# A gated delta-rule block on one core: v's projection split about the first scores, the gate's about the third, fewer copies of TensorE's loop, loads reordered

**Trace summary.** One profiled execution on the slowest core, in us unless ns is written; L12 is line 12 of the kernel. 1 busy time (PEld: TensorE's weight loads), 2 busy tenths in 40 slices (PEclk: granted clock), 3 DMA queues, 4 the chain that ended last, 5 costly groups with the idle time before them and its releaser, 6 DMA issues.

```text
span 2705.2 us, 224996 instructions
## 1 busy us (share of the span) xinstructions
PE 2298.0 (85%) x102472; PEld 1742.0 (64%) x102472; DVE 1605.1 (59%) x3940; ACT 1629.6 (60%) x3048; POOL 459.2 (17%) x555
## 2 busy tenths in 40 slices
PE   4778878988888898888889888888988888888875
PEld 2466656666666666666667666666666666666664
DVE  2455356655666665566666556666655666665543
ACT  2555445666666666666666666666665666666544
POOL 1011111111111111111111111111211111121110
PEclk8789789999999999999999999999999999999887
DMA  3334443455555445555544555554445555444541
GB/s 76 84 102 109 112 124 102 123 141 141 146 131 139 117 123 136 142 144 140 138 118 123 133 138 142 144 136 121 122 134 137 140 144 134 130 120 121 134 121 49
DMA packets 692946, 339.10 MB, mean 125 GB/s; under 512 B 551794, under 2 KB 651728, under 8 KB 692816
## 3 DMA queue, kind: packets, MB, share of 16 engines
q1 hardware_dynamic: 692816, 337.67, 47.1%
HBM read 35.57 MB, written 16.78 MB: 19 GB/s over the span
## 4 chain that ended last, share of the span: by engine, by line
PE 77%; issue 10%; DVE 7%; DMA 4%; ACT 1%; SPq 0%; DVEq 0%; ACTq 0%
PE bank L562 14%; PE bank L716 10%; PE bank L695 9%; PE bank L687 9%; PE bank L707 6%; PE bank L585 4%; PE bank L699 4%; PE bank L667 4%; PE bank L614 4%; DMA uq_a<-uqv 4%; PE bank L569 2%; PE bank L629 2%; DVE uqv L1253 2%; PE bank L594 2%; PE bank L579 2%
## 5 line engine op out<-in xcount | busy, mean ns | idle before, releaser
L469 POOL TENSOR_TENSOR state<-moved,edge 128x512 f32<-128x512 f32 x252 | 292.6, 1161 | 1891.5 <-DVE moved L1069 1891.5
L834 ACT ACTIVATE parts<-bank,cf 128x256 f32<-128x256 f32 x512 | 215.1, 471 | 363.6 <-DVE o_col L1063 358.0
L695 PE MATMUL bank<-parts,w_now 32*32 32x64 f32 x16512 | 414.5, 221 | 5.7 <-DMA w_now<-w_row 2.9
L562 PE MATMUL bank<-x_col,w_kqv 128*128 128x512 f32 x768 | 376.3, 634 | 37.1 <-issue 36.4
L699 PE MATMUL bank<-aq_now,delta 32*32 32x16 f32 x16512 | 398.4, 178 | 5.2 <-issue 5.2
L699 PEld LDWEIGHTS bank<-aq_now,delta 32*32 32x32 f32 x16512 | 386.5, 109 | 2.1 <-issue 2.1
L695 PEld LDWEIGHTS bank<-parts,w_now 32*32 32x32 f32 x16512 | 373.4, 110 | 18.1 <-issue 5.9
L716 PE MATMUL bank<-uq_now,s_now 32*32 32x24 f32 x32768 | 360.3, 188 | 18.7 <-issue 18.6
L716 PEld LDWEIGHTS bank<-uq_now,s_now 32*32 32x32 f32 x32768 | 334.1, 106 | 29.5 <-issue 23.0
L1063 DVE TENSOR_TENSOR o_col<-qs,bank 128x64 f32<-128x64 f32 x512 | 89.7, 217 | 431.6 <-PE bank L699 427.8
L1092 DVE COPY_PREDICATED aq<-ci,bank 128x128 f32<-128x128 int32 x256 | 77.1, 301 | 434.2 <-PE bank L687 358.7
(11 more groups left out here) (99 smaller groups left out, 3801.6 us busy)
## 6 DMA issues: line engine op xcount, KB each, us to landing
s_now<-state SPq DMA_DIRECT2D x256, 256.0 KB, 2.7
uq_now<-uqv SPq DMA_DIRECT2D x256, 192.0 KB, 2.6
t_now<-t_t SPq DMA_DIRECT2D x256, 128.0 KB
w_now<-w_row SPq DMA_DIRECT2D x256, 128.0 KB
uq_a<-uqv SPq DMA_DIRECT2D x64, 384.0 KB
low<-uqv SPq DMA_DIRECT2D x64, 384.0 KB
x_col<-in_xt_dram SPq DMA_DIRECT2D x32, 512.0 KB, 3.7
w_a<-w_col SPq DMA_DIRECT2D x64, 256.0 KB
```

Source lines behind the costliest of these rows:

```text
L469: pool.tensor_tensor(state[:, qc, :, :, :].rearrange("p m b v -> p (m b) v"), moved[m % 2][:, :, :, :].rearrange("p m b v -> p (m b) v"), ...
L562: mm = pe.matmul(ps[:, :], w_kqv[:, a, w, f * P:(f + 1) * P], x_col[:, a, :], start=a == 0, stop=a == KT - 1)
L695: pe.matmul(ds_bank[quarter(h), m, :, :].rearrange("p b v -> p (b v)"), w_now[quarter(h), m, :], parts[quarter(h), m, :, :].rearrange("p b ...
L834: act.activation(parts[:, :, b, :], p2_bank, ACT.Copy, scale=cf[:, C_TAKE + b:C_TAKE + b + 1])
```

**Old kernel.**

| | before |
|---|---|
| time, median of 3 runs (lowest to highest) | 2699.11 us (2698.57 to 2700.31) |
| the profiled execution: its own time / its span | 2707.01 us / 2705.2 us |
| granted TensorE clock, mean over the span | 0.94 |
| TensorE matmul busy | 2298.0 us (85%) |
| ScalarE / VectorE busy | 1629.6 us (60%) / 1605.1 us (59%) |
| GpSimd busy | 459.2 us (17%) |
| DMA | 339.10 MB, mean 125 GB/s |
| instruction DMA (queues q8 and q14) | 0.72 MB and 0.70 MB |

**Reference program.**

```python
q = silu(x @ Wq); k = l2norm(silu(x @ Wk)); v = silu(x @ Wv)        # by head
log_f = log_sigmoid(x @ Wf1 @ Wf2); beta = sigmoid(x @ Wbeta) * 2
k_ = -beta * k
# two steps for each token: (g, a, b, k, v, q) =
#   (log_f, k_ * exp(log_f), k, 0, 0, 0)  and  (0, k_, k, k, v, q)
S = exp(g)[..., None] * S + a[..., None] * (b . S) + k[..., None] * v   # S: 32x32 for each head
o = q . S                                                           # at every second step
y = o * sigmoid(x @ Wog1 @ Wog2)
y = rmsnorm_by_head(y) * norm_w
x = layernorm(x + y @ Wo)
x = layernorm(x + x @ W.T + b + x @ (up_aux @ (lora_up @ (lora_down @ down_aux))))
```

**Change tried.**

- Slots 0 and 1: `dense0` is cut into v's first and second half of 128 columns, `dense1` into the gate and the small projection. The first part of each now stands before the first pair of scores of its slot, the second between the pairs. The same holds ahead of the loop.
- TensorE's groups: 0 and 1 are written out, 2 to G-3 are the loop, two are written out at the end, five bodies in place of seven. The other engines' loops stay.
- Loads: the first x_col, then the small weights, wk, wq and constants under a semaphore of their own (`early_in`), on which TensorE and ScalarE begin; the rest behind them. The low-rank chain moves from TensorE's start to behind dense stages 2, 3 and 4 of the first filling group, in PSUM banks 0 to 2. The waits on `set_up` move to where they are needed.

```diff
@@ -208,6 +208,7 @@
                 return psum[3 + i - 2]
             return psum[5 + AT[(stage, i)] % RING]
 
+        early_in = signal("early_in", 0)
         weights_in = signal("weights_in", 0)
         lora_step = signal("lora_step", 0)
         lora_copied = signal("lora_copied", 0)
@@ -315,29 +316,32 @@
 
         block = ctx.enter_context(nc.Block())
 
-        loads = [(w_kqv[:, :, 0, :], wk.rearrange("(a p) n -> p a n", p=P)),
-                 (w_kqv[:, :, 1, :], wq.rearrange("(a p) n -> p a n", p=P)),
-                 (w_kqv[:, :, 2, :], wv.rearrange("(a p) n -> p a n", p=P)),
-                 (w_small[:, :, 0:HD], wf1.rearrange("(a p) n -> p a n", p=P)),
+        early = [(w_small[:, :, 0:HD], wf1.rearrange("(a p) n -> p a n", p=P)),
                  (w_small[:, :, HD:2 * HD], wog1.rearrange("(a p) n -> p a n", p=P)),
                  (w_small[:, :, 2 * HD:SMALL], wbeta.rearrange("(a p) n -> p a n", p=P)),
+                 (w_kqv[:, :, 0, :], wk.rearrange("(a p) n -> p a n", p=P)),
+                 (w_kqv[:, :, 1, :], wq.rearrange("(a p) n -> p a n", p=P)),
                  (w_second[0:HD, :], wf2), (w_second[HD:2 * HD, :], wog2),
                  (w_second[2 * HD:SMALL, :], const_f[2 * HD:SMALL, C_EXPAND:C_EXPAND + D]),
+                 (cf[:, :], const_f[:, 0:C_LOAD])]
+        loads = [(lora_d, lora_down_t), (lora_u, lora_up_t), (aux_d, down_aux), (aux_u, up_aux_t),
+                 (w_kqv[:, :, 2, :], wv.rearrange("(a p) n -> p a n", p=P)),
                  (w_out[:, :, :], wo.rearrange("(a p) n -> p a n", p=P)),
                  (w_ffn[:, :, :], ffn_wt.rearrange("(a p) n -> p a n", p=P)),
                  (bias_row[:, :], ffn_b.rearrange("(a n) -> a n", a=1).to_broadcast([P, D])),
-                 (norm_col[:, :], norm_w),
-                 (cf[:, :], const_f[:, 0:C_LOAD]), (ci[:, :], const_i),
-                 (lora_d, lora_down_t), (lora_u, lora_up_t), (aux_d, down_aux), (aux_u, up_aux_t)]
+                 (norm_col[:, :], norm_w), (ci[:, :], const_i)]
         n_weights = 16 * len(loads)
 
         @block.sync
         def _(sp):
             first, second, third = (sp.alloc_register(f"count{i}") for i in range(3))
+            xt_view = xt.rearrange("(a p) t -> p a t", p=P)
+            sp.dma_start(x_col[:, :, :], xt_view[:, :, 0:TOK]).then_inc(x_col_in.handle, 16)
+            for dst, src in early:
+                sp.dma_start(dst, src).then_inc(early_in.handle, 16)
             for dst, src in loads:
                 sp.dma_start(dst, src).then_inc(weights_in.handle, 16)
 
-            xt_view = xt.rearrange("(a p) t -> p a t", p=P)
             rows = x.rearrange("g t d -> (g t) d").rearrange("(n p) d -> p n d", p=P)
             out_rows = out.rearrange("g t d -> (g t) d").rearrange("(n p) d -> p n d", p=P)
 
@@ -413,7 +417,7 @@
                         if there(j - 2):
                             sp.wait_ge(h_normed[0].handle, left)
                         sp.dma_start(x_row[:, :, :], rows[:, bass.ds(at, TT), :]).then_inc(x_row_in.handle, 16)
-                    if n == 0 and there(j + 2):
+                    if n == 0 and there(j + 2) and not (isinstance(j, int) and j == -2):
                         left, at = held(sp, first, filled["v"].at(j + 1, HF)), held(sp, second, (j + 2) * TOK)
                         sp.wait_ge(set_up.handle, N_SET_UP)
                         if there(j + 1):
@@ -523,16 +527,21 @@
             freed = pe.alloc_register("freed")
             opened = pe.alloc_register("opened")
 
-            pe.wait_ge(weights_in.handle, n_weights)
-            pe.matmul(psum[5][0:RANK, 0:D], lora_d, aux_d, start=True, stop=True).then_inc(lora_step.handle, 1)
-            pe.wait_ge(lora_copied.handle, 1)
-            pe.matmul(psum[6][0:UD, 0:D], lora_u, lora_a, start=True, stop=True).then_inc(lora_step.handle, 1)
-            pe.wait_ge(lora_copied.handle, 2)
-            for a in range(KT):
-                pe.matmul(psum[7][:, a * D:(a + 1) * D], lora_b[:, a * P:(a + 1) * P],
-                          aux_u, start=True, stop=True).then_inc(lora_step.handle, 1)
-            pe.wait_ge(lora_copied.handle, 2 + KT)
-            pe.wait_ge(set_up.handle, N_SET_UP)
+            def merge(step):
+
+                if step == 0:
+                    pe.wait_ge(weights_in.handle, n_weights)
+                    pe.matmul(psum[0][0:RANK, 0:D], lora_d, aux_d, start=True, stop=True).then_inc(lora_step.handle, 1)
+                elif step == 1:
+                    pe.wait_ge(lora_copied.handle, 1)
+                    pe.matmul(psum[1][0:UD, 0:D], lora_u, lora_a, start=True, stop=True).then_inc(lora_step.handle, 1)
+                else:
+                    pe.wait_ge(lora_copied.handle, 2)
+                    for a in range(KT):
+                        pe.matmul(psum[2][:, a * D:(a + 1) * D], lora_b[:, a * P:(a + 1) * P],
+                                  aux_u, start=True, stop=True).then_inc(lora_step.handle, 1)
+
+            pe.wait_ge(early_in.handle, 16 * len(early))
 
             def claim(j, stage, i):
 
@@ -555,13 +564,12 @@
                 pe.wait_ge(drained[s].handle, drained[s].at(j - back + STAGES[s][0], (k + 1) * PER_BANK[s]))
                 return bank(stage, i)
 
-            def project(j, stage, w):
-                for f in range(HF):
-                    ps = claim(j, stage, f)
-                    for a in range(KT):
-                        mm = pe.matmul(ps[:, :], w_kqv[:, a, w, f * P:(f + 1) * P], x_col[:, a, :],
-                                       start=a == 0, stop=a == KT - 1)
-                    mm.then_inc(filled[stage].handle, 1)
+            def project(j, stage, w, f):
+                ps = claim(j, stage, f)
+                for a in range(KT):
+                    mm = pe.matmul(ps[:, :], w_kqv[:, a, w, f * P:(f + 1) * P], x_col[:, a, :],
+                                   start=a == 0, stop=a == KT - 1)
+                mm.then_inc(filled[stage].handle, 1)
 
             def expand(j, stage, lo, hi):
                 for f in range(HF):
@@ -617,11 +625,17 @@
 
             def dense0(j):
                 if there(j + 1):
-                    project(j, "v", 2)
+                    project(j, "v", 2, 0)
+
+            def dense0_more(j):
+                if there(j + 1):
+                    project(j, "v", 2, 1)
 
             def dense1(j):
                 if there(j + 1):
                     expand(j, "gate", HD, 2 * HD)
+
+            def dense1_more(j):
                 if there(j + 2):
                     ps = claim(j, "small", 0)
                     pe.wait_ge(x_col_in.handle, x_col_in.at(j + 2, 16))
@@ -631,13 +645,15 @@
 
             def dense2(j):
                 if there(j + 2):
-                    project(j, "k", 0)
+                    for f in range(HF):
+                        project(j, "k", 0, f)
                 if there(j + 1):
                     turn_scores(j)
 
             def dense3(j):
                 if there(j + 2):
-                    project(j, "q", 1)
+                    for f in range(HF):
+                        project(j, "q", 1, f)
                 if there(j - 2):
                     turn_rows(j)
                 if there(j + 2):
@@ -679,6 +695,7 @@
                         mm.then_inc(filled["tt"].handle, 1)
 
             dense = (dense0, dense1, dense2, dense3, dense4, dense5, dense6, dense7)
+            more = (dense0_more, dense1_more)
 
             def scores(c):
 
@@ -742,14 +759,14 @@
                 pe.reg_add(turn16, turn16, 16)
                 pe.reg_mov(part, s)
 
-                def some(lo, hi):
+                def some(lo, hi, work=dense):
                     if hi - lo == 1:
-                        dense[lo](j)
+                        work[lo](j)
                     else:
                         with pe.If_lt(part, (lo + hi) // 2):
-                            some(lo, (lo + hi) // 2)
+                            some(lo, (lo + hi) // 2, work)
                         with pe.Else():
-                            some((lo + hi) // 2, hi)
+                            some((lo + hi) // 2, hi, work)
 
                 def pair(c):
                     if there(j + 1):
@@ -765,8 +782,9 @@
 
                 with pe.If_lt(part, 4):
                     with pe.If_lt(part, 2):
+                        some(0, 2)
                         pair(0)
-                        some(0, 2)
+                        some(0, 2, more)
                         pair(1)
                     with pe.Else():
                         some(2, 4)
@@ -787,21 +805,25 @@
 
             for j in range(-2, 0):
                 for n in range(CH):
+                    dense[n](j)
                     if n < 2:
                         first_pair(j, 2 * n)
-                    dense[n](j)
-                    if n < 2:
+                        more[n](j)
                         first_pair(j, 2 * n + 1)
+                    if j == -2 and 2 <= n < 5:
```

(21 more changed lines are left out.)

**Forecast.** TensorE was taken to bound the kernel, busy for 85% of the span. Filled wait 90, less 10 for bank emptying, plus 12 at the start and 10 for copies gave 102 us less: 2597 us, range 2568 to 2642.

**Effect.** Run time went down by 2.9%.

2623.27 us, median of 4 runs (2616.22 to 2626.38), beside 2699.71 us (2698.57 to 2705.89) for the kernel before: ratio 0.9709, 95% interval 0.9684 to 0.9733, or 76 us less. The profiled execution after took 2623.78 us, its span is 2622.0 us, 83.2 less than that of before.

The account below looks back on a forecast made before the run.

Parts of the forecast that it names:

- The main cause: First scores of each group: half of v's projection fills the wait for copy uq_a<-uqv; 3.2 us a group, 90 us.
- the start: Before group 0: small projection 9 us earlier by reordered loads, 2.6 more from half of v's projection; 12 us in the sum.
- ScalarE emptying the banks: Between first and second scores of each group: ScalarE must empty their banks sooner; 0.3 us a group given back, 10 us.
- the fall of the clock would be saved outright: First scores of each group: idle time shrinks to some 0.3 us, no fall expected, scores take 1.56 us instead of 2.78.
- the two copies of the loop: TensorE's written-out groups: each new copy pays 2.86 us issue gap and a 4.37 us wait; two fewer give about 10 us.

**Why the prediction was right in its range and too large in its sum.**

The forecast was 2597 us, 102 less than before; the time is 2623.27, 76 less. Sums "in 25 groups" below are over groups 4 to 28, which are in TensorE's loop in both kernels.

**The main cause was named.** Before, the first scores of each group waited some 2.9 us for a DMA copy and then ran at the 1.2 GHz level (2.78 us, the second scores 1.56). Half of v's projection, which needs no copy, now runs in that wait. With this alone the old kernel took 2632.34 us, 68.6 less; with this alone undone the new kernel took 2701.65, no faster than before, since what the start and the copies win is lost again in slots 0 and 1. Slot 0, where it acts, fell from 381.6 to 305.1 us in 25 groups, 3.06 us each; I had reckoned 3.2 less 0.3 for ScalarE emptying the banks. No such wait shows: TensorE waited once for ScalarE's copy of the scores, 1.3 us in the whole span.

**The step that failed: that the fall of the clock would be saved outright.** I argued from idle gaps: one of 0.70 us had left the clock at 1.00, so no fall was expected. That holds in slot 0. But the loop's 25 groups gained 34.5 us, not the 71 that 80 us in 28 groups means for them, mostly because the falls came back elsewhere: (1 - granted clock) x time was 42.7 us before, all in slot 0, and 44.3 after, in slots 1, 3 and 4. What the loop keeps is 1.4 us a group; with v's cut alone in the old kernel it kept 2.4, 59.2 us in 25 groups, so most of what is missing is the price of the gate's new place.

- Slot 1 gave back 29.5 us. The change puts the gate's product, 32 rows deep, directly behind the scan's 32x32 products and ahead of the scores; in 10 of 25 groups the clock fell there. With gate and small projection both back between the scores the kernel took 2598.44 us and slot 1 had no fall; with the gate left at its new place but taken over 128 rows of other data, 2599.08 us and no fall. So this half of the change costs 25 us. Some 8 to 12 of the 29.5 us stay in these runs (slot 1 took 298.1 and 301.4 us in 25 groups, 289.8 before) and are not clock. The 8 come with one more branch: with v's cut alone in the old kernel, where slot 1 kept its order and got only an empty first part with its branch, it took 297.5 us, and its first scores began behind a gap of 0.65 us in place of 0.39.
- Slot 4 gave back 12.6 us. The clock fell in slots 3 and 4, in and behind the 8- and 32-row products of beta and f. With these and the gate's over 128 rows none of the 25 groups had a fall. The order of slots 3 and 4 was not changed: in the kernel before and with v's projection put back whole, which have a fall in slot 0 of every group, there was none here. With v's cut alone in the old kernel there were nine (15.4 us lost), so v's cut by itself brings them. Why a fall in slot 0 spares slot 4, and why only some groups have one, is open.

**Mis-sized to the other side: the two copies of the loop.** I priced them at 10 us, from one gap of 2.86 us and one longer wait of 4.37 us in a group that was written out; with seven bodies again the kernel took 2647.79 us, 24.5 more. That is net of fewer falls of the clock: in its profile the first group of the loop and the last three groups took 36.3 us more, the 25 between 16.3 less. Entering new code costs several gaps. Before, the first group of the loop had gaps of 3.19, 3.81 and 5.08 us, put down to "issue", from its first slot to the start of the second:

```profile
370.69 0.17 PE L699 MATMUL bank<-aq_now,delta 32*32 32x16 f32 x1 [3.19 <-issue]
...
375.99 0.25 PE L716 MATMUL bank<-uq_now,s_now 32*32 32x24 f32 x2 [3.81 <-issue]
...
393.41 1.08 PE L707 MATMUL bank<-x_now,t_now 32*32 32x32 f32 x64 [5.08 <-issue]
```

After, the same group is the second of the loop and has 0.71 us at most; group 3 fell from 99.5 to 75.6 us. The queues that carry instructions show what goes with the gaps. Their packets, MB and share over group 3, before and then after:

```profile
q8 instruction: 6, 0.10, 0.4%
q14 instruction: 3, 0.02, 0.1%
```

```profile
q14 instruction: 3, 0.02, 0.1%
```

Before, q8 moved six packets of instructions in that group, at least one inside each of the three gaps; after, it moved six packets in group 2, the first of the loop there, and in both kernels none in groups 4 to 28. Over the whole span it moved 44 packets before, 32 after and 43 with seven bodies again. The Trainium skill ("Runtime: NRT & Kernel Launch", section "Instruction fetch mechanics") says that a taken branch to code that is not at hand stalls until a DMA has fetched it. The gaps and the packets in them agree with that.

**Right in the main: the start.** 12 us were forecast, 9 for the loads and 2.6 for the half of v moved into the first wait; group 0 begins 13.9 us earlier. The small projection begins at 8.62 us in place of 18.47, the first scores 7.9 us earlier, and v's part between the scores takes 2.26 us in place of 5.24. The last 3 us were not forecast and need not come from the loads: with v's cut alone and the old loads group 0 began 9.3 us earlier, and with the new loads it began anywhere from 88.6 to 95.9 us (92.6 in the kernel after).

In the sum of 102 = 90 - 10 + 12 + 10 two terms thus had errors of opposite sign: the loop gained far less than 80, the copies 24.5 in place of 10. That they partly cancel is luck: with the copies at 10 the time would have been about 2638 us by my estimate (2623.3 + 14.5), just inside the range's end of 2642. The best order that was run is the change with slot 1 in the old order, 2598.44 us.

**What to carry to other kernels.**

Work that needs no transfer belongs ahead of the wait for one, and the wait's price includes the slow stretch behind it. But read the granted clock over all of the loop afterwards, not only where it used to fall: a slow stretch can come back in a busy place, behind narrow products. Each written-out copy of a long loop body is paid when it is first entered; count the gaps of a whole first pass, not one, and look for them beside the instruction queue's packets.

**What the hardware showed that I had not expected.**

TensorE's clock fell with the engine busy and no idle time above 0.69 us in slots 0 and 1 ahead of it: 0.51 granted from 983.0 to 986.5 us, behind a 32-row product. Replacing three narrow products by 128-row ones of the same columns brought the loop's granted clock from 0.98 to 1.00. The Trainium skill ("TensorE: Matmul & The Clock Gate", section "A second HAM failure mode: psum-queue depth-cycling") says of a kernel in bf16 that frequent short idle times between groups of matmuls made its clock swing between the two levels. The short gaps are here too (0.41 to 0.69 us), but alone they do not decide it: with the gate over 128 rows they were as long (0.29 to 0.69 us) and slot 1 had no fall.

Narrow products overlap: a product 32 rows deep began 0.37 us after the start of one 8 rows deep that took 0.69 us; slot 3 took 0.7 us longer in each group (310.0 against 292.0 us in 25) when the 8- and 32-row products became 128 rows deep.
